# Summing the products of two rounds together in a factorised pair-interaction kernel

**Trace summary.** One profiled execution on the slowest core, in us unless ns is written; L12 is line 12 of the kernel. 1 busy time (PEld: TensorE's weight loads), 2 busy tenths in 40 slices (PEclk: granted clock), 3 DMA queues, 4 the chain that ended last, 5 costly groups with the idle time before them and its releaser, 6 DMA issues.

```text
span 313.8 us, 2735 instructions
## 1 busy us (share of the span) xinstructions
PE 192.2 (61%) x861; PEld 94.2 (30%) x861; DVE 157.8 (50%) x181; ACT 79.2 (25%) x135; POOL 105.5 (34%) x112
## 2 busy tenths in 40 slices
PE   0769014032014312100288999999999999999997
PEld 0435002020003102000153453444444544444441
DVE  2895042012003001000249998989988899888310
ACT  2330210000001000020133874553522531340032
POOL 5777777777777777770000000000000000000000
PEclk9986755555555555755579999999999999999999
DMA  6989630000003300000067697977752456425000
GB/s 197 396 309 238 130 114 14 13 14 13 13 13 93 107 13 13 15 13 2 3 233 183 218 265 187 253 249 190 169 134 60 105 105 137 99 39 131 0 0 0
DMA packets 21648, 35.12 MB, mean 112 GB/s; under 512 B 4658, under 2 KB 6898, under 8 KB 21635
## 3 DMA queue, kind: packets, MB, share of 16 engines
q1 hardware_dynamic: 18178, 33.18, 38.1%
q0 software_dynamic: 3456, 1.78, 3.0%
HBM read 27.60 MB, written 7.34 MB: 111 GB/s over the span
## 4 chain that ended last, share of the span: by engine, by line
PE 45%; another core or an unknown queue 32%; DVE 10%; issue 8%; ACT 3%; DMA 1%; SPq 0%; DVEq 0%
PE u_ps L750 16%; PE z_ps L774 12%; PE hidden_ps L794 4%; DVE stack_sb L642 3%; DVE product_sb L614 3%; PE u_ps L685 2%; PE u_ps L830 2%; PE hidden_ps L701 2%; ACT stack_sb L501 2%; PE turn_ps L712 2%; DMA factor_sb<-in_short_tables 1%; DVE stack_sb L631 1%; DVE w_rest L585 1%; PE turn_ps L794 1%
## 5 line engine op out<-in xcount | busy, mean ns | idle before, releaser
L614 DVE TENSOR_TENSOR product_sb<-u_ps,factor_sb 128x1024 f32<-128x1024 f32 x93 | 110.9, 1220 | 17.8 <-PE u_ps L750 17.4
L387 POOL DMA_INDIRECT rows_sb<-in_tbl,ids_sb x108 | 105.3, 975 | 35.3 <-issue 32.6
L750 PE MATMUL u_ps<-stack_sb,w_sb 128*128 128x512 f32 x209 | 75.6, 457 | 3.1 <-DVE product_sb L614 2.4
L685 PE MATMUL u_ps<-stack_sb 128*128 128x512 f32 x56 | 26.1, 595 | 83.9 <-issue 44.7
L642 DVE SCALAR_TENSOR_TENSOR stack_sb<-z_w_sb,codes_sb,u_ps 128x512 fp32r<-128x512 uint8 x28 | 19.8, 744 | 103.8 <-remote 91.3
L774 PE MATMUL z_ps<-product_sb,constants_sb 128*32 128x512 f32 x372 | 50.1, 604 | 0.0
L750 PEld LDWEIGHTS u_ps<-stack_sb,w_sb 128*128 128x128 f32 x209 | 34.9, 192 | 49.4 <-DVE product_sb L614 34.5
L685 PEld LDWEIGHTS u_ps<-stack_sb 128*128 128x128 f32 x56 | 14.6, 281 | 92.8 <-issue 49.5
L501 ACT ACTIVATE stack_sb<-turn_ps 64x512 fp32r<-64x512 f32 x54 | 31.9, 591 | 29.1 <-PE turn_ps L712 28.6
L496 ACT ACTIVATE stack_sb<-hidden_ps 128x512 fp32r<-128x512 f32 x12 | 7.2, 597 | 118.0 <-remote 70.1
L701 PE MATMUL hidden_ps<-stack_sb,constants_r 128*128 128x512 f32 x28 | 14.6, 594 | 31.1 <-DVE stack_sb L642 30.2
(11 more groups left out here) (34 smaller groups left out, 77.9 us busy)
## 6 DMA issues: line engine op xcount, KB each, us to landing
w_sb<-w_parts SPq DMA_DIRECT2D x56, 256.0 KB
w_raw<-in_w_tiles SPq DMA_DIRECT2D x14, 256.0 KB
w_parts<-w_head SPq DMA_DIRECT2D x14, 256.0 KB
w_parts<-w_rest SPq DMA_DIRECT2D x14, 256.0 KB
z_w_sb<-in_short_ids SPq DMA_DIRECT2D x6, 512.0 KB, 4.8
rows_sb<-in_tbl,ids_sb POOLq DMA_INDIRECT x108
z_w_sb<-in_w SPq DMA_DIRECT2D x1, 1536.0 KB, 8.2
factor_sb<-in_short_tables SPq DMA_DIRECT2D x2, 384.0 KB
```

Of the source, the lines that this page charges most:

```text
L387: pool.indirect_dma_start(rows_sb[:, j // QUAD - GATHERED_BLOCK, t, j % QUAD, :], None, tables[j], bass.IndirectOffsetOnAxis(ap=ids_sb[:, ...
L614: dve.tensor_tensor(product_sb[:, k % PRODUCT_SLOTS, :, :], u_ps[:, half:half + 2, :], factor, ALU.mult).then_inc(multiplied, 1)
L685: last = nc.tensor.matmul(u_ps[:, g % FOUND_SLOTS, :], table_weights(j, chunk, t), one_hot_sb[:, (LOW_CHUNKS * j + chunk) % ONE_HOT_SLOTS, :],
L750: last = nc.tensor.matmul(u_ps[:, s % 4, :], w_sb[:, c % W_SLOTS, slot, :], stack_sb[:, j, :], start=n == 0, stop=n == len(passes) - 1)
```

**Old kernel.**

- median of three runs: 315.61 us
- profiled execution, its own time: 315.61 us
- its span: 313.8 us
- mean granted TensorE clock: 0.793 of full speed
- TensorE matmuls busy: 192.2 us, 61%
- VectorE busy: 157.8 us, 50%
- ScalarE busy: 79.2 us, 25%
- GpSimd busy: 105.5 us, 34%
- chain that ended last: TensorE 45%, an unknown queue or core 32%, VectorE 10%, issue 8%

**Computes.**

```python
e = jnp.stack([tbl_f[ids[:, f]] for f in range(39)], axis=1)      # 512 x 39 x 32
p = e[:, ROW, :]; q = e[:, COL, :]                                # all pairs i < j
z = jnp.einsum('bpc,apc,bpa->bp', p, w, q)                        # 512 x 741
h = jnp.concatenate([z, dense_ctx], axis=1)
h = jnp.maximum(h @ W_top1 + b_top1, 0.0)                         # 757 -> 512
h = jnp.maximum(h @ W_top2 + b_top2, 0.0)                         # 512 -> 256
y = h @ W_top3
```

**Patch.** The sums of two rounds are issued together, behind the second projection of each even round. Products have six slots instead of four. The second layer's weights go into `w_raw`, the staging buffer of the pair matrices, and their load and five small ones move behind the last use of that buffer, two rounds after the last matrices are cut. The early part of the first layer lies in the rows buffer, whose blocks the hidden layer takes in another order.

```diff
-PRODUCT_SLOTS = 4
+PRODUCT_SLOTS = 6
...
+        w2_sb = w_raw[:].rearrange("p s (m n) -> p (s m) n", n=HIDDEN2)
...
-        w2_sb = sbuf("w2_sb", [LANES, M1, HIDDEN2])
-        early_sb = sbuf("early_sb", [LANES, 2, BATCH])
...
-        hidden1_sb = rows_flat[:, 0:M1 * BATCH].rearrange("p (m b) -> p m b", m=M1)
+        hidden1_rows = rows_flat[:, 0:M1 * BATCH].rearrange("p (m b) -> p m b", m=M1)
+        early_sb = hidden1_rows[:, 0:2, :]
+        hidden1_sb = [hidden1_rows[:, (m + 2) % M1, :] for m in range(M1)]
...
+            def load_tail():
+                sp.wait_ge(w_rests_cut, W_CHUNKS)
+                sp.dma_start(w2_sb, w2.rearrange("(m p) n -> p m n", p=LANES)).then_inc(tail_loaded, 16)
...
-            sp.dma_start(w2_sb[:], w2.rearrange("(m p) n -> p m n", p=LANES)).then_inc(tail_loaded, 16)
...
+                if r == max(W_CUT_ROUND) + 2:
+                    load_tail()
...
                 if 2 * r + 1 < UNITS:
                     contract(2 * r + 1)
                 if r - 2 == Z_LAST_ROUND[-2]:
                     place_dense()
-                if r:
+                if r and r % 2 == 0:
+                    add_up(r - 2)
                     add_up(r - 1)
```

More of the change, by code:

```diff
@@ L427, in store_parts @@
                     sp.dma_start(w_raw[:, c % 2, :], w_tiles[c + 2]).then_inc(w_loaded[c % 2], 16)
+            def load_tail():
+                sp.wait_ge(w_rests_cut, W_CHUNKS)
+                sp.dma_start(w2_sb, w2.rearrange("(m p) n -> p m n", p=LANES)).then_inc(tail_loaded, 16)
+                sp.dma_start(w3_sb[:], w3).then_inc(tail_loaded, 16)
+                sp.dma_start(b1_sb[:], b1).then_inc(tail_loaded, 16)
+                sp.dma_start(b2_sb[:], b2).then_inc(tail_loaded, 16)
+                sp.dma_start(dense_sb[:], dense_t).then_inc(tail_loaded, 16)
+                sp.dma_start(placing_sb[:], placing).then_inc(tail_loaded, 16)
             def spread(c):
@@ L558, in _ @@
                     act.wait_ge(early_made, 2)
-                    act.activation(early_sb[:], hidden_ps[:], ACT.Copy).then_inc(early_kept, 1)
+                    act.activation(early_sb, hidden_ps[:], ACT.Copy).then_inc(early_kept, 1)
             keep_z(Z_CHUNKS - 1)
@@ L567, in _ @@
                     act.wait_ge(hidden1_summed, m - 1)
-                    source = hidden1_sb[:, m, :]
-                act.activation(hidden1_sb[:, m, :], source, ACT.Relu,
+                    source = hidden1_sb[m]
+                act.activation(hidden1_sb[m], source, ACT.Relu,
                                bias=b1_sb[:, m:m + 1]).then_inc(hidden1_kept, 1)
@@ L670, in _ @@
                 dve.wait_ge(hidden1_made, m + 1)
-                dve.tensor_tensor(hidden1_sb[:, m, :], hidden1_ps[m], early_sb[:, m - 2, :],
+                dve.tensor_tensor(hidden1_sb[m], hidden1_ps[m], early_sb[:, m - 2, :],
                                   ALU.add).then_inc(hidden1_summed, 1)
@@ L830, in _ @@
                     last = nc.tensor.matmul(hidden2_ps[n], w2_sb[:, m, LANES * n:LANES * (n + 1)],
-                                            hidden1_sb[:, m, :], start=m == 0, stop=m == M1 - 1)
+                                            hidden1_sb[m], start=m == 0, stop=m == M1 - 1)
                     if m == M1 - 1:
```

**Forecast.** TensorE and VectorE together were taken to bound the pair-tile rounds. VectorE's idle time of 28 us (18 + 3 + 7) instead of 17.6, plus 0.9 us, made plus 11 us, taken as 10: 325.5 us, range 317.5 to 331.

**Effect.** The kernel now needs 4.4% more time.

The changed kernel takes 331.45 us (median of 12 runs, 326.0 to 333.73) against 317.63 us before (12 runs, 312.27 to 317.83): 1.044 times as long, 95% interval 1.035 to 1.054. It is slower, by 13.8 us. The ratio and its interval come from the fast runs of both kernels, those within 1.5% of a kernel's fastest.

A forecast was written before the change was run, and what follows sets the result against it.

The forecast's parts named there:

- two adjacent sums cost nearly twice one: TensorE's doubled sum: a second adjacent sum costs 0.9 to 1.0 us, so two take about 1.9 us instead of 1.00.
- The rival, that adjacent sums overlap: TensorE's sums are mostly fill and drain, the window closes to about 2.44 us; about 311 us (faster by over 2%: 0.08).
- a sum behind the dense product: TensorE: this sum starts 0.98 us behind the dense product, both of the same narrow form, so switches are worth little.
- The path behind a product: Even rounds: 0.64 us to the sums, about 1.9, 0.76 to the product, about 0.05 signalling; 3.35 to 3.4 us.
- two units are the limit and product slots don't help: u_ps holds two units, so a projection waits for the product two units back; six product slots don't loosen that.
- VectorE's idle time, the term that makes up the loss: VectorE before its products: about 28 us idle instead of 17.6, most of the forecast plus 11 us.
- 18 us behind the doubled sums: VectorE starves about 0.95 us in 23 windows, less some 0.4 us in the ten whose round cuts an item.
- 3 us for longer projections and turns: In the windows where VectorE starves, longer projections and turns add about 3 us.
- 7 us of other causes: VectorE's idle time of other causes stays about 7 us.
- 0.95 us was forecast: VectorE's wait per even-round window: path of 3.35 to 3.4 us against two products, 2.44 us.
- The sum behind the last projection: End of the pair rounds: the doubled sum behind the last projection adds 0.9 us.
- Shaving the forecast from 11 to 10 us: Total loss taken as 10 us, not 11, since part of one sum's 1.00 us may be fixed.

**Why the prediction was right in its mechanism and short in its size.**

The prediction was 325.5 us, 317.5 to 331, slower by over 2% with a chance of 0.66. The kernel took 331.45 us, just above the range. The main cause of the loss: two adjacent sums take TensorE 1.85 us, in which it makes no projection, while PSUM holds only two units for VectorE, 2.3 us of products, part of which is used up before the sums begin. VectorE starves behind each doubled sum, and its idle time ahead of its products rose from 17.6 to 33.3 us; TensorE then waits for VectorE, and its idle time ahead of its projections rose from 3.1 to 16.2 us. With one sum per round put back and all else of the change kept, the kernel took 316.96 us against 316.97 us of the kernel before on the same chip.

- That two adjacent sums cost nearly twice one: right. 1.85 us against 0.99 us; the fixed part is only 0.13 us. The rival, that adjacent sums overlap, falls. The forecast had read it off a sum behind the dense product, which is another form (4 matmuls over 16 rows, not 8 over 128), so the reading alone was weak ground.
- The path behind a product: second projection, doubled sum, next projection, product, forecast at 3.35 to 3.4 us. Right where nothing else stands in it: 0.04, 0.73, 1.85 and some 0.75 us make 3.37 us, and 13 of the 22 paths around a doubled sum measured 3.33 to 3.37 us; eight with longer projections or turns took 3.53 to 4.04 us, one at the lower clock 5.38 us. The Trainium skill, in "TensorEngine Tiling (Array Packing)", under "Tiling Modes", says that changing the tiling mode drains TensorE. The trace agrees: the first two matmuls of a projection behind a sum take 0.66 to 0.68 us, and two that follow other full-width matmuls without a wait 0.46 to 0.48 us. These 0.2 us, and the 0.13 us, are the gain that pairing could give, once in two rounds.
- That two units are the limit and product slots don't help: right, and shown: with six banks instead of four for the projections, TensorE three units ahead, and the first layer's parts between the rounds left out, VectorE's idle time in the rounds falls from 27.5 to 5.4 us; six rounds that hold no such part in any kernel took 16.7 us instead of 19.9 us (17.4 us before the change). The Trainium skill, in "PSUM — Partial Sum Buffer", under "Specifications (TRN2)", gives 8 banks per partition. No run here tries more; the kernel declares eight (four for the projections, two for the first layer, one each for the sums and the turns), so the third unit took the first layer's two.
- VectorE's idle time, the term that makes up the loss: here the prediction failed. It added 18 us behind the doubled sums, 3 us for longer projections and turns and 7 us of other causes to 28 us, and took 17.6 us of before off, so 10.4 us more. But 5.7 of the 17.6 us stood ahead of the first product, outside the rounds, and no term of the 28 us names them. Within the rounds idle time went from 12.1 to 27.5 us, 15.4 us more. That 28 us lies near 27.5 us is luck. Ahead of the odd rounds' first products stood 25.1 us, not 21, and elsewhere 2.5 us, not 7.
- Why these stretches were longer: the prediction took 2.44 us for the two products, twice the 1.22 us of one alone. Back to back each starts 1.14 us after the one ahead, so VectorE is done earlier and waits 1.07 to 1.1 us in the plainest rounds, where 0.95 us was forecast, and 0.74 us where it cuts an item, instead of 0.55 us.
- The range left out the clock. In rounds 3 and 4 (counted from 0) TensorE waited 1.61 us for ScalarE's copy of an item and then ran some 3 us at its lower level; that pair took 8.67 us. It took 7.11 us in the kernel with VectorE's matrix cuts moved, where TensorE waited 1.60 us as well but the clock stayed up. So at most 1.6 us went to the clock; a part may be the moved cut.
- The sum behind the last projection, forecast at 0.9 us: from last product to end 22.4 us instead of 21.8 us. The stage of the products has the rest, 14.9 us.
- Shaving the forecast from 11 to 10 us for a fixed part of the sum was a step without a row; the fixed part of 0.13 us was in the 1.9 us already.

A check of the place of the idle time: with VectorE's ten cuts of matrices, 0.68 us each, moved from odd to even rounds, so into the idle stretches behind the doubled sums, the changed kernel took 325.43 us and its stage of products 6.1 us less, up to 1.6 us of it the clock's. The same move in the kernel before, which has no such stretches, made it slower, 320.93 us against 316.97 us; most of that lies in one pair of rounds, where TensorE waited 1.63 us for its matrices and ran at a mean granted clock of 0.66 afterwards.

What pairing gives back to TensorE did not show with VectorE's load lightened either: with products over half the samples the kernel took 316.29 us in pairs and 310.36 us one by one. Most of the difference lies in the look-up stage and in one pair of rounds with a stop and a low clock; the other rounds take 121.0 us in pairs and 120.2 us one by one. In the changed kernel TensorE's busy time on the sums did fall, from 50.1 to 45.9 us:

```profile
L774 PE MATMUL z_ps<-product_sb,constants_sb 128*32 128x512 f32 x372 | 50.1, 604 | 0.0
```

```profile
L781 PE MATMUL z_ps<-product_sb,constants_sb 128*32 128x512 f32 x372 | 45.9, 606 | 0.0
```

But the chain that ended last runs through the doubled sums, so these 4.2 us are gone in the 13.1 us that TensorE idles longer.

**What to carry to other kernels.**

Before two blocks of work are joined in one engine's queue to save a switch, compare the joined block's length (here 1.85 us plus a projection on each side, 3.37 us) with the work that the next engine has in stock (two products, 2.3 us); the stock is counted in PSUM units, and slots behind the other engine don't lengthen it. When the stock can't grow, short blocks spread evenly beat long ones here, and whatever else the starved engine has to do belongs where it starves, as long as nothing waits for it (moved matrix cuts made matrices come late in the kernel before). Where instructions of one engine follow each other, take their distance in the trace, not the duration of one alone.

**What the runs showed of the hardware.**

- A VectorE product of 128x1024 out of PSUM lasts 1.22 us alone, but eight in a row take 9.18 us, so each starts 1.14 us after the one ahead.
- A stop of TensorE in the rounds can bring the lower clock level, and need not. The profiled kernels hold seven stops of 1.36 to 1.63 us there. After three of them (1.61 us in the changed kernel, 1.60 us with halved products in pairs, 1.63 us in the kernel before with moved cuts) the clock was at its lower level for some 3 us. After the other four (1.60 us in the changed kernel with moved cuts, 1.36 us with halved products, 1.60 and 1.51 us with three units) it stayed up. What decides was not tried, nor why only the kernels with sums in pairs wait 1.6 us for ScalarE in rounds 3 and 4.
- The look-up stage, with VectorE waiting for "another core or an unknown queue" while GpSimd issues its 108 gathers, ended anywhere from 155 to 165 us, in kernels that are nearly alike in that stage. Whole times scatter as much: 21 further runs of the kernel before on three chips lie between 304.25 and 321.33 us, most of them between 316 and 318 us. What sets this was not tried.
